# Attention block on one core: the products of the projection chunks issued as pairs on the column halves of TensorE

**Trace summary.** How to read it: one execution, slowest core, us unless ns; L and a number is a source line. 1 busy time by engine, 2 the same in 40 slices (tenths; PEclk the granted TensorE clock), 3 DMA queues, 4 the chain that set the end, 5 groups by cost and what they waited for, 6 DMA issues and landing times.

```text
span 3440.5 us, 87686 instructions
## 1 busy us (share of the span) xinstructions
PE 3402.3 (99%) x36464; PEld 1915.8 (56%) x36464; DVE 2952.9 (86%) x4565; ACT 2655.2 (77%) x4747; POOL 947.9 (28%) x920
## 2 busy tenths in 40 slices
PE   6999999999999999999999999999999999999999
PEld 3555555555555555555555555555555555555554
DVE  8888888888888888888888888888888888888887
ACT  5787877778777787777877778787787877878776
POOL 2222322323232232322323223232232322323222
PEclk9999999999999999999999999999999999999999
DMA  3112221222212222222221212222122221222112
GB/s 120 37 55 81 67 80 42 71 78 69 81 54 71 64 71 84 61 60 63 78 83 58 69 50 87 74 61 75 48 81 75 60 84 40 80 80 67 47 32 93
DMA packets 218636, 234.82 MB, mean 68 GB/s; under 512 B 27776, under 2 KB 153728, under 8 KB 218240
## 3 DMA queue, kind: packets, MB, share of 16 engines
q1 hardware_dynamic: 218240, 229.22, 22.6%
HBM read 136.33 MB, written 34.08 MB: 50 GB/s over the span
## 4 chain that ended last, share of the span: by engine, by line
PE 97%; DVE 2%; ACT 0%; DMA 0%; issue 0%; POOL 0%; SPq 0%; DVEq 0%; ACTq 0%
PE turned L345 40%; PE scores L431 22%; PE att_acc L440 21%; PE turned L452 14%; DVE neg_max L746 1%; DVE pT L754 1%; PE scores L345 0%; DMA pT<-x 0%; DVE w_qkv L834 0%; PE scores L356 0%; DVE xn L901 0%; DVE k_nat L797 0%; DVE stats L710 0%; DVE w_proj L864 0%; ACT xn L598 0%
## 5 line engine op out<-in xcount | busy, mean ns | idle before, releaser
L746 DVE TENSOR_REDUCE neg_max<-scores 128x1 f32<-128x1024 f32 x1024 | 1251.9, 1223 | 454.5 <-PE scores L431 447.2
L619 ACT ACTIVATE pT<-turned 128x512 f16<-128x512 f32 x2048 | 1111.3, 594 | 483.9 <-PE turned L452 480.4
L754 DVE TENSOR_TENSOR pT<-turned,pT 128x512 f16<-128x512 f32 x2048 | 1309.3, 681 | 3.0 <-ACT pT L619 3.0
L608 ACT ACTIVATE probs<-scores,neg_max 128x1024 f32<-128x1024 f32 x1024 | 1143.9, 1117 | 8.1 <-DVE neg_max L746 6.5
L431 PE MATMUL scores<-k_nat,q_nat 64*128 64x512 f16 x3072 | 837.9, 380 | 4.2 <-ACT probs L608 3.6
L431 PE MATMUL scores<-k_swap,q_swap 64*128 64x512 f16 x3072 | 837.9, 380 | 0.0
L452 PEld LDWEIGHTS turned<-ident,probs 64*128 64x128 f32 x16384 | 671.7, 139 | 215.7 <-DVE pT L754 13.3
L440 PE MATMUL att_acc<-pT,v_sb 128*64 128x512 f16 x6144 | 761.4, 383 | 0.1
L345 PE MATMUL turned<-xn,w_qkv 128*128 128x512 f16 x3072 | 711.3, 381 | 5.1 <-DVE w_qkv L834 5.0
L452 PE MATMUL turned<-ident,probs 64*128 64x64 f32 x16384 | 674.6, 222 | 11.7 <-DVE pT L754 11.6
L345 PEld LDWEIGHTS turned<-xn,w_qkv 128*128 128x128 f16 x3072 | 280.9, 98 | 328.5 <-DVE w_qkv L834 5.1
(11 more groups left out here) (74 smaller groups left out, 1591.2 us busy)
## 6 DMA issues: line engine op xcount, KB each, us to landing
x_in<-x SPq DMA_DIRECT2D x240, 256.0 KB, 3.3
q_swap<-q_nat SPq DMA_DIRECT2D x256, 128.0 KB, 2.4
recip_rows<-recip_dram SPq DMA_DIRECT2D x256, 128.0 KB, 3.1
resid<-x SPq DMA_DIRECT2D x128, 256.0 KB, 3.4
out<-out_sb SPq DMA_DIRECT2D x120, 256.0 KB, 2.4
k_swap<-k_nat SPq DMA_DIRECT2D x128, 128.0 KB, 2.4
recip_dram<-recip_turned SPq DMA_DIRECT2D x512, 1.0 KB
att<-att_spare SPq DMA_DIRECT2D x32, 256.0 KB, 3.1
```

The source lines that it names most:

```text
L608: nc.scalar.activation(probs[:, t % 2, :], scores[:, t % 2, :], ACT.Exp, bias=neg_max[:, t % 4:t % 4 + 1], accum_out=row_sum[:, t // 8 % 2 ...
L619: nc.scalar.activation(pT[:, half % 2, 0, :, tile, q0:q0 + HD], turned_bank(J, bank).rearrange("p (s q) -> p s q", q=HD), ACT.Copy)\
L746: nc.vector.tensor_reduce(neg_max[:, t % 4:t % 4 + 1], scores[:, t % 2, :], AX.X, ALU.max, negate=True).then_inc(max_ready, 1)
L754: nc.vector.tensor_tensor(part[1], turned_bank(J, bank).rearrange("p (s q) -> p s q", q=HD), part[0], ALU.subtract).then_inc(pT_lo, 1)
```

**Timings so far.**

- time, median of 3 runs: 3442.24 us (3440.97 to 3442.72)
- the profiled execution's own time: 3442.27 us
- its span in the profile: 3440.5 us
- PE (matmul) busy: 3402.3 us, 99%, 36,464 instructions
- PEld (weight load) busy: 1915.8 us, 56%, 36,464 instructions
- VectorE, ScalarE, GpSimd busy: 86%, 77%, 28%
- chain that ended last: PE 97%, DVE 2%
- granted TensorE clock: 9 of 9 in all 40 slices, mean 1.0

**Task.**

```python
B, C, H, W = (16, 512, 32, 32)
xn = ((xg - mean) * jax.lax.rsqrt(var + EPS)).reshape(b, c, s)
xn = (xn * norm_g[None, :, None] + norm_b[None, :, None]).astype(x.dtype)
qkv = jnp.einsum('oc,bcs->bos', qkv_w, xn) + qkv_b[None, :, None]
q, k, v = jnp.split(qkv, 3, axis=1)              # each to (b, 8 heads, 64, s)
w = jnp.einsum('bhct,bhcs->bhts', q * scale, k * scale)
w = jax.nn.softmax(w.astype(jnp.float32), axis=-1).astype(qkv.dtype)
a = jnp.einsum('bhts,bhcs->bhct', w, v).reshape(b, c, s)
h = jnp.einsum('oc,bcs->bos', proj_w, a) + proj_b[None, :, None]
return (xf + h).reshape(b, c, *spatial)
```

**Change tried.** Each matmul of `split_product` becomes two: the 128 weight columns are cut in two halves of 64 (`HD` is 64), and each half writes its own 64 partitions of the result. Both take the same moving operand. The order of the three parts, the sums in PSUM and the semaphores stay.

```diff
             def split_product(dst, w, r, n, count):
 
                 for j, (i, k) in enumerate(((0, 0), (1, 0), (0, 1))):
-                    last = nc.tensor.matmul(dst, w(i), r(k), start=n == 0 and j == 0, stop=n == count - 1 and j == 2)
+                    for h in range(2):
+                        at = slice(h * HD, (h + 1) * HD)
+                        last = nc.tensor.matmul(dst[at, :], w(i)[:, at], r(k), start=n == 0 and j == 0,
+                                                stop=n == count - 1 and j == 2)
                 return last
```

**Predicted.** The prediction took TensorE, busy 99% of the span, to bound the kernel. It summed 3442 + 0 (q, k, output chunks) + 4 (v chunks) = 3446 us, with a range of 3438 to 3495 us.

**Outcome.** About level: a run takes 0.34% more time than it did.

The changed kernel takes 3453.61 us (median of 8 runs, 3452.94 to 3454.48), the kernel before 3441.86 us beside it: a ratio of 1.0034, 95% interval 1.0023 to 1.0045. It is 11.7 us slower.

A forecast was written before the change was run, and what follows sets the result against it.

The forecast's parts named there:

- The two halves run side by side: Projection chunks: two matmuls on the array's column halves cost what one whole matmul costs, about 213 ns at 512 moving columns.
- the issue of more instructions holds nothing up: Projection chunks: instructions can issue 15 ns apart, as in the transposes, while a v chunk needs one in 27 ns.
- The q, k and output chunks keep their 2.70 us: Chunks for q, k and output: each pair of half matmuls costs one whole matmul, so they add 0 us.
- A v chunk loses up to 3 ns at every one of its 24 steps: 128 v chunks: half-width loads may stretch steps from 107 to 110 ns, 9 us in all; half, 4 us, entered the sum.
- The clear loss of 70 us: v chunks: a step's two half loads go one after the other, steps take about 130 ns, giving 3512 us.

**Why the prediction was off in its likeliest case.**

The change slowed the kernel by 11.7 us (3441.86 to 3453.61 us, ratio 1.0034). The main cause is two delays at places where TensorE changes the shape in which it uses its array and a weight load isn't hidden. The larger one is at 30 group-mean products, which are still whole and now stand behind products of another column width. Under these their load doesn't start: 0.12 became 0.32 us, 5.9 us in all. Cutting these products into halves as well brought the time to 3448.34 us, 5.3 us back. The other one is at the start of the 512 projection chunks: the step from the first product to the second takes 240 instead of 227 ns (with 256 moving columns 133 instead of 120), a chunk became 10.9 ns longer in the chain, and that is 5.5 us in all. The first load of a chunk takes 106 ns in halves where it took 96.

- **The two halves run side by side, and the issue of more instructions holds nothing up: right.** Behind the first step the distance between products in a chunk is 216 ns with 512 moving columns and 109 ns with 256, whole or in halves, with 7,728 more matmuls in the program.
- **The q, k and output chunks keep their 2.70 us, a term of nothing: wrong.** They take 2.71 us, are three quarters of the chunks, and cost 3.7 us in the chain. With only the v chunks put back to whole products the kernel still took 3449.93 us. The mistake was in the reading of the start. I took 213 ns for a step and found 0.14 us at the start both for whole products and for the pairs of the product with the values. The step is 216 ns. With it, 2.70 us less six steps is 1.40 us, while the six pairs took 1.42: the 16 ns were in the rows already, as a difference between 12 whole products and six pairs.
- **A v chunk loses up to 3 ns at every one of its 24 steps, 9 us, of which I took half, 4 us: wrong.** A load of 110 ns fits a step of 109 ns without slowing it. A v chunk lost 16 ns in its own length, 13 of them at its first step: the cost is per chunk, not per product, and 1.8 us in the chain.
- **The group-mean products: missed, and they are the largest term.** They follow a chunk and use the whole array, and I looked only at the lines that the change edits. No term of the sum stood for them; they are half of the loss.
- **The clear loss of 70 us, by half loads that go one after the other: did not come.** The two loads of a pair start 2 to 4 ns apart and take 110 ns each.
- **The numbers.** The forecast of 3446 us was 7.6 us too low; the range, 3438 to 3495 us, held the time. No change within 0.2% had been called likelier (0.54) than a loss over 0.2% (0.40), and it was the loss. That the forecast lay on the slow side at all was luck: its 4 us stood for slower steps in the v chunks, which did not come, and the delays that came stood in no term.

Statements of the Trainium skill bear on the two terms. "TensorE: Matmul & The Clock Gate", section "Weight-path perf modes — Fast Weight Load (FWL) and DoubleRow", says that the fast weight load is on when the number of weights is 128 and the type isn't FP32. "TensorEngine Tiling (Array Packing)", section "Gotcha 2: Feature Incompatibilities", in the Trainium skill too, says that column tiling excludes it. The trace agrees in direction, 98 ns for 128 columns against 110 for 64, and shows how little that is worth here. The same page of the Trainium skill says, under "Key Properties", that a change of tiling mode drains TensorE. The trace agrees: a load after such a change starts 308 ns after the start of the last product of 512 columns, instead of 1 or 2 ns after it.

That the longer first load is what lengthens the first step was not tried by itself. It rests on the records. Pairs on the row halves, with a first load of 93 ns, have a first step of 226 ns; whole products, with 96 ns, 227; pairs on the column halves, with 106 ns, 240, in both kernels. Two instructions in place of one don't do it, then, or the row pairs would show it. The 13 ns stand already between the loads: the second load of the same half starts 28 ns after the first in pairs on the column halves, and 15 ns after it in whole products and in row pairs. Whether the length of the load does it, or something else that goes with column halves, stays open.

**What to carry to other kernels.**

Where matmuls followed each other in one shape, cutting each into column halves was free, even where the load (110 ns) is as long as the step (109 ns). The price was paid where the shape changes, since the first load after it is exposed: 0.20 us with whole float32 weights, 0.15 us with shorter loads in halves. So ask of such a change which products stand before and behind the edited ones, untouched ones too, and how often a stage starts. When a chain of thousands of stages is read at 10 ns, take the step from start-to-start distances before you divide: 3 ns of error in the step hid the 16 ns by which each chunk grew.

**What the runs showed of the hardware that was not expected.**

- A weight load of 64 columns takes longer than one of 128 in float16, 110 against 98 ns; in float32 it is the other way round, 135 to 137 against 188 to 191 ns.
- In one shape a load starts 1 to 2 ns after the start of the product ahead of it. After a change of column width it starts about 308 ns after that with 512 moving columns, and 201 ns with 256. From whole products to the row halves it is the same 308 ns, before the change too.
- The price of a change of width isn't fixed: 0.11 us between float16 products, 0.20 us to the whole float32 product (which has two matmuls), 0.15 us to the same product in halves.
- The profile laid the idle time ahead of the group-mean load to ScalarE's exponential, though matching the column width alone made it go.
